# The token-list matmuls of a mixture-of-experts layer issued one tile earlier on TensorE

### Which function is being tuned?

```python
def _L0_ffn_ref(x, choice_w, w1, w2):
    k = S * N_EXPERT_CAPACITY // E
    probs = softmax(einsum('bsd,ed->bse', x, choice_w))
    G, I = top_k(swapaxes(probs, -1, -2), k)           # per batch and expert
    x_in = take_along_axis(x[:, None], I[..., None], axis=2)
    h = silu(einsum('bekd,edf->bekf', x_in, w1))
    x_mlp = einsum('bekf,efd->bekd', h, w2)
    return zeros_like(x).at[b_idx, I].add(G[..., None] * x_mlp)

xn = layernorm(x)
out = x + attention(xn) + _L0_ffn_ref(xn, choice_w, w1, w2)
```

### What was edited?

TensorE issues the four parts of the list behind the up tiles 3, 4, 5 and 6; before, it did so behind the up tiles 4, 5, 6 and 7. Nothing is changed on the other engines: VectorE still makes the four parts in its turns 2 to 5 and reads the sum in turn 7. The number and kind of instructions stay as they were, and so do the semaphores that they wait for.

```diff
                         last.then_inc(up_done, 1)
-                        if u % HALVES == 0 and m >= 4:
-                            make_list(e * B + (u // HALVES + 1), m - 4)
+                        if u % HALVES == 0 and 3 <= m <= 6:
+                            make_list(e * B + (u // HALVES + 1), m - 3)
```

### Where does the old version spend its time?

The page is one execution under the profiler, slowest core; times in us unless marked ns, Lnnn a source line. Parts: engine busy times, 40 slices in busy tenths (PEclk is TensorE's granted clock), DMA queues, the critical chain, the costliest instruction groups (busy, mean ns, idle before and its releaser), DMA issues.

```text
span 2554.0 us, 38730 instructions
## 1 busy us (share of the span) xinstructions
PE 2447.2 (96%) x12990; PEld 2075.8 (81%) x12990; DVE 1436.1 (56%) x3019; ACT 665.3 (26%) x1108; POOL 1095.8 (43%) x938
## 2 busy tenths in 40 slices
PE   6999989999999989859999999999999999999997
PEld 5999978879999878748888888888888888888886
DVE  6666668976666679852454354353534534543543
ACT  3222223322222223222232232322322322322322
POOL 0000014420000044365656666575666666565665
PEclk9999989999999989979999999999999999999999
DMA  4111012321101143233252252342332432522422
GB/s 158 54 45 66 33 44 87 102 95 37 66 33 66 42 129 102 82 87 64 48 110 52 47 114 45 64 100 46 77 84 51 106 55 45 115 48 47 114 46 42
DMA packets 106796, 181.63 MB, mean 71 GB/s; under 512 B 31760, under 2 KB 31760, under 8 KB 106768
## 3 DMA queue, kind: packets, MB, share of 16 engines
q0 software_dynamic: 39552, 68.75, 15.0%
q1 hardware_dynamic: 67216, 112.57, 14.5%
HBM read 112.83 MB, written 68.42 MB: 71 GB/s over the span
## 4 chain that ended last, share of the span: by engine, by line
PE 83%; DVE 10%; issue 3%; DMA 1%; POOL 1%; DVEq 1%; SPq 1%; ACT 0%; POOLq 0%; ACTq 0%
PE ps L1030 27%; PE ps L1031 27%; PE ps L1032 27%; DVE thr L776 2%; DVE work L849 2%; DVE xo L877 1%; DVE k_lo L865 1%; PE ps L1046 1%; DVE mark L766 1%; DMA xo<-in_L_attn_x_dram 1%; POOL rows L428 1%; DVE rden L853 1%; DVE rden L855 1%; PE ps L1199 1%; DVE cand L762 0%
## 5 line engine op out<-in xcount | busy, mean ns | idle before, releaser
L428 POOL DMA_INDIRECT rows<-normed_rows,idx_row x528 | 563.7, 1068 | 207.9 <-issue 207.9
L1030 PE MATMUL ps<-xi_hi,w_hi 128*128 128x512 f32 x1024 | 404.8, 395 | 27.2 <-DVE xi_lo L960 27.2
L1030 PE MATMUL ps<-w_hi,h_hi 128*128 128x512 f32 x1024 | 401.8, 392 | 0.0
L1031 PE MATMUL ps<-xi_lo,w_hi 128*128 128x512 f32 x1024 | 400.7, 391 | 0.0
L1032 PE MATMUL ps<-xi_hi,w_lo 128*128 128x512 f32 x1024 | 399.0, 390 | 0.0
L1031 PE MATMUL ps<-w_lo,h_hi 128*128 128x512 f32 x1024 | 398.8, 389 | 0.0
L1032 PE MATMUL ps<-w_hi,h_lo 128*128 128x512 f32 x1024 | 398.6, 389 | 0.0
L407 POOL TENSOR_TENSOR vv_lo<-qT,vv_hi 128x512 fp32r<-128x512 f32 x64 | 83.5, 1306 | 728.6 <-ACT vv_hi L536 728.6
L997 DVE CAST h_hi<-hf 128x512 fp32r<-128x512 f32 x256 | 111.6, 436 | 417.0 <-ACT hf L580 415.9
L473 POOL DMA_INDIRECT out_dram<-y,idx x128 | 220.7, 1724 | 281.5 <-ACT y L599 262.5
L580 ACT ACTIVATE hf<-ps 128x512 f32<-128x512 f32 x256 | 153.1, 598 | 513.7 <-PE ps L1032 513.6
(11 more groups left out here) (157 smaller groups left out, 4446.7 us busy)
## 6 DMA issues: line engine op xcount, KB each, us to landing
w_raw<-in_L_ffn_w_dram SPq DMA_DIRECT2D x36, 512.0 KB, 8.1
w_raw<-in_L_ffn_w_dram SPq DMA_DIRECT2D x9, 2048.0 KB
xo<-in_L_attn_x_dram SPq DMA_DIRECT2D x34, 512.0 KB, 3.8
normed_rows<-xn SPq DMA_DIRECT2D x34, 512.0 KB, 3.0
xo<-in_L_attn_x_dram SPq DMA_DIRECT2D x64, 256.0 KB, 2.6
out_dram<-xo SPq DMA_DIRECT2D x64, 256.0 KB, 2.0
rows<-normed_rows,idx_row POOLq DMA_INDIRECT x528, 2.6
qT<-in_L_attn_W_qkv_dram SPq DMA_DIRECT2D x3, 1024.0 KB, 7.6
```

What stands on the lines that cost most here:

```text
L428: nc.gpsimd.indirect_dma_start(rows[:, tt, a, :], None, pieces[:, :], bass.IndirectOffsetOnAxis(ap=idx_row[:, b, first_tile + tt, a:a + 1] ...
L1030: nc.tensor.matmul(dst, a_hi, b_hi, start=start, stop=False, skip_group_check=True)
L1031: nc.tensor.matmul(dst, a_hi, b_lo, start=False, stop=False, skip_group_check=True)
```

### How long did it take before?

| what | value |
|---|---|
| time, median of 3 runs | 2554.61 us (2553.6 to 2555.81) |
| time of the profiled execution | 2555.81 us |
| its span from the first to the last instruction | 2554.0 us |
| PE busy | 2447.2 us, 96% of the span |
| DVE busy | 1436.1 us, 56% |
| POOL busy | 1095.8 us, 43% |
| ACT busy | 665.3 us, 26% |
| granted TensorE clock, mean | 0.981 of full speed |

### What happened to the run time?

The kernel now needs 0.66% more time.

The kernel is slower: 2572.01 us (2569.92 to 2573.37, 4 runs) against 2555.09 us before (2553.6 to 2555.81, 4 runs). The ratio is 1.0066 with a 95% interval of 1.0049 to 1.0084, so the change costs about 17 us, 12.5 to 21.5 by the interval. The forecast was 2578 us with a range of 2567 to 2586.

The account below looks back on a forecast made before the run. TensorE was taken to bound the experts' stage, so its waits lengthen the kernel: 1.3 + 0.9 + 0.6 + 0.2 = 3.0 us for an expert, 24 us for eight, giving 2578 us, range 2567 to 2586.

Parts of the forecast that it names:

- The first group of a unit: Experts' stage: TensorE waits for the first one-hot part, 1.3 us in units splitting w2 weights, 0.6 us in the others.
- The third group: Its part hangs on the stalled up tile; 0.9 us more in units splitting w2 weights, about 0.2 us in the others.
- the handover: From VectorE's finished part to TensorE's list group: 0.2 us, a guess, for the semaphore and the first weight load.
- The second and fourth groups: List groups whose parts should be in time; the fourth's tile ended before the second stall.
- The other side: Slack in TensorE's queue hides the stalls, or VectorE catches up within the unit: 2555 us; chance 0.06 within 0.2%.

### Why was the prediction right in direction and mechanism, and 40% too large in the cost?

**What bounds the kernel.** The prediction said that TensorE is the bound in the experts' stage and that any wait there lengthens the kernel. Shown: the groups of small matmuls that build the token list start late by 19.8 us in all, and the stage from its first to its last matmul grew by 19.0 us, from 1422.4 to 1441.5 us. Almost nothing was hidden; the other 0.8 us wasn't followed up.

**The main cause.** The list matmuls now stand one up tile (2.72 us) earlier, while VectorE makes their one-hot parts when it did before; TensorE works in order and waits for the part, with all up matmuls behind it. This is shown from two sides. With the change kept and VectorE's list work moved one turn earlier as well, the kernel took 2556.9 us, 1.0003 (0.9993 to 1.0013) of the time before, with no late group. With the change kept and only the order within VectorE's turns altered in the units that also split the w2 weights, so that the part is finished 0.6 us sooner there, the cost fell from 17 us to about 9 us (2564.52 us). The place of the matmuls by itself costs nothing that these runs resolve.

**The first group of a unit.** Each list is built in a unit by four groups, one for each one-hot part. The prediction compared when the first group is due with when the part ends and expected 1.3 us in the units that also split the w2 weights and 0.6 us in those that don't. Measured: 1.12 to 1.17 us (1.47 in the first expert, whose excess wasn't followed up) and 0.45 us.

**The third group.** It expected a second stall, as the way from the list group before it through silu and VectorE's turn takes longer than TensorE's step from one group to the next: 0.9 and 0.2 us. Measured: 0.68 and 0.09 us. In the units with the w2 weights VectorE's turn begins 0.83 us after the second group starts, the part ends 2.89 us later (the prediction had 2.96), and with the handover of 0.05 that makes 3.77 us, where TensorE needs 3.09. In the other units the part ends 0.6 us sooner in its turn, and the whole is 3.17 us. In the w2 units it fell to 3.09 to 3.25 us as well when VectorE made the part ahead of the weights. So the length of this way sets the second stall. With only the first two groups moved, the third was in time and the kernel took 2569.27 us, so this is a separate cost, worth some 6 us of delays in all. The second and fourth groups were expected in time. The second were; the fourth were late by up to 0.09 us, 0.6 us in all.

**The step that failed: the handover.** The prediction added 0.2 us to each of the four stalls of an expert for the semaphore and the first weight load, marked as a guess. In the trace a waiting list group starts 0.05 to 0.06 us after the end that is shown for the one-hot part; no run shows 0.2. That is about 0.15 us too much for each stall: 4 x 8 x 0.15 = 4.8 us. Taken from the forecast 24 us it leaves 19.2 us, beside the 19.0 us by which the stage grew. The guess could have been replaced by rows of the kernel before. When it built its very first list, ahead of the experts' stage, TensorE waited for the same parts:

```profile
1081.98 4.62 DVE L916 TENSOR_TENSOR one_lo<-rank_lo,iota_bf 128x1024 bf16<-128x1024 bf16 x4
...
1086.66 0.38 PE L1199 MATMUL ps<-pay,one_lo 128*128 128x16 bf16 x8 [0.76 <-DVE one_lo L916]
```

The last of the four parts ended at 1081.98 + 4.62 = 1086.60, and the group started 0.06 us later.

**The rest.** The stage grew by 19.0 us and the median time by 17. In the profiled executions the span grew by 17.6 us, mainly as the stage started 1.8 us earlier after the change; that start moved between 1114.3 and 1117.7 us over the five kernels, though none of them alters what comes before. For the medians, the interval of 12.5 to 21.5 us holds 19.

**The other side.** The prediction's way to no change was that slack in TensorE's queue hides the stalls, or that VectorE catches up within the unit. Neither kept the time. In the units with the w2 weights the first two one-hot parts start 2.80 us apart (1307.74 and 1310.54), which gains nothing on a bare up tile of 2.72 us. After the first stall VectorE was ahead again, and the second group found its part ready, but the time that TensorE had lost stayed lost, and the third group waited for VectorE's next turn.

### What carries over to other kernels?

Before moving a consumer in an in-order queue, subtract the end of the producer's work from the start at which the consumer would now be due, in every kind of unit of the loop. Here the first list group was due at 1306.73 us and its part ended at 1307.80 us, and the sign decided the outcome. Then follow the loop once round: the producer's turn hangs on an earlier result of the consumer's own engine, and a second stall comes wherever the way from there through the turn is longer than the consumer's step, 3.77 against 3.09 us here. Moved together with its producer, the consumer cost nothing here, and gained nothing either.

### What did the runs show of the hardware that was not expected?

The handover from VectorE to TensorE was short: a waiting list group of eight matmuls, weight load included, started 0.05 to 0.06 us after the shown end of the part it waited for. And TensorE's idle time is understated by its own row: 14.7 us are listed as waited for the one-hot parts, where the delays from start to start add up to 19.8 us. The shown end of a matmul lies 0.16 us behind the start of the next in an undisturbed row, which takes 0.16 us from each of the 24 waits listed (3.8 us) and leaves the shorter ones out (1.3 us).
